# Reordering VectorE's work on a block, and dropping a GpSimd wait, in the weighted sweeps of a graph network

### What does this kernel compute?

```python
h = jax.nn.relu(edge_feat @ W1 + b1)                 # 32 -> 64; the last layer: 8 -> 64 -> 64, silu
w = (h @ W2 + b2).reshape(e, 4, MUL, MUL)            # MUL = 8
w_000, w_011, w_101, w_110 = (w[:, 0], w[:, 1], w[:, 2], w[:, 3])
s = node_attr[:, :MUL]
v = node_attr[:, MUL:].reshape(n, MUL, 3)
s_e = s[src]
v_e = v[src]
m0 = ALPHA * (jnp.einsum('ei,eio->eo', s_e * sh0[:, None], w_000) + C110 * jnp.einsum('eim,em,eio->eo', v_e, sh1, w_110))
m1 = ALPHA * (jnp.einsum('ei,em,eio->eom', s_e, sh1, w_011) + jnp.einsum('eim,eio->eom', v_e * sh0[:, None, None], w_101))
out0 = jax.ops.segment_sum(m0, dst, num_segments=n)
out1 = jax.ops.segment_sum(m1.reshape(e, MUL * 3), dst, num_segments=n).reshape(n, MUL, 3)
```

### What does the change do?

In GpSimd's program the wait for `w_ready` at every second block goes. In VectorE's program the products with the scalar weights (`to_s`, the last read of the bank, which signals `w_used`) move ahead of the fold of `v_v` into `prod`; the fold goes behind the vector product from `sums`, and the reduction of `to_s` comes last and carries `msg_ready`. The wait ahead of the first of them becomes one lower, since it now needs `scaled` alone, and the vector product's wait for `sums` stands directly behind the reduction that makes `sums`.

```diff
--- before.py
+++ after.py
@@ -580,8 +580,6 @@
                 turns = Turns(pool, k)
                 with turns.flat() as g:
                     for s in range(SLOTS):
-                        if s % PAIR == 0:
-                            pool.wait_ge(w_ready, g * SLOTS + (s + 1))
                         hold(pool, loaded[s], (g + 1) * 32, started)
                         for t in range(TILES):
                             pool.indirect_dma_start(rows[s][:, t, :], None, table,
@@ -798,20 +796,20 @@
                             if s == 0:
                                 bases = win.bases(i * SLOTS)
                             add_window(n, banks[s % 2], bases[s])
-                            dve.wait_ge(vec, n * VEC + 4)
-                            dve.tensor_tensor(
-                                prod[s][:, :, MUL:MUL + V_V].rearrange("p t (o i) -> p t o i", i=MUL // 2),
-                                v_v[:, :, :, 0:MUL // 2], v_v[:, :, :, MUL // 2:], ALU.add)
+                            dve.wait_ge(vec, n * VEC + 3)
                             dve.tensor_tensor(to_s[:, :, :, :], w_s,
                                               scaled[:, :, None, 0:2 * MUL].broadcast_to([P, TILES, MUL, 2 * MUL]),
                                               ALU.mult).then_inc(w_used, 1)
                             dve.tensor_reduce(sums[:, :, :], s_v[:, :, :, :], AX, ALU.add).then_inc(vec, 1)
-                            dve.wait_ge(w_used, n + 3)
-                            dve.tensor_reduce(prod[s][:, :, 0:MUL], to_s[:, :, :, :], AX, ALU.add)
                             dve.wait_ge(vec, n * VEC + 5)
                             dve.tensor_tensor(prod[s][:, :, MUL + V_V:].rearrange("p t (o m) -> p t o m", m=3),
-                                              sums[:, :, :, None].broadcast_to([P, TILES, MUL, 3]), harm,
-                                              ALU.mult).then_inc(msg_ready, 1)
+                                              sums[:, :, :, None].broadcast_to([P, TILES, MUL, 3]), harm, ALU.mult)
+                            dve.tensor_tensor(
+                                prod[s][:, :, MUL:MUL + V_V].rearrange("p t (o i) -> p t o i", i=MUL // 2),
+                                v_v[:, :, :, 0:MUL // 2], v_v[:, :, :, MUL // 2:], ALU.add)
+                            dve.wait_ge(w_used, n + 3)
+                            dve.tensor_reduce(prod[s][:, :, 0:MUL], to_s[:, :, :, :], AX, ALU.add)\
+                               .then_inc(msg_ready, 1)
                     win.next_window(p)
                 dve.sem_inc(w_used, PAIR)
 
```

### Where does the old version spend its time?

One profiled execution on the slowest core, in us unless ns is written; L12 is line 12 of the kernel. 1 busy time (PEld: TensorE's weight loads), 2 busy tenths in 40 slices (PEclk: granted clock), 3 DMA queues, 4 the chain that ended last, 5 costly groups with the idle time before them and its releaser, 6 DMA issues. The chain is left out here.

```text
span 14659.9 us, 303219 instructions
## 1 busy us (share of the span) xinstructions
PE 12422.4 (85%) x89467; PEld 9314.8 (64%) x89467; DVE 12169.1 (83%) x24377; ACT 5829.3 (40%) x12984; POOL 9120.7 (62%) x9516
## 2 busy tenths in 40 slices
PE   7999899888877877777777799799788888888888
PEld 4666666655567777777777677677555555555555
DVE  7999999999977777777777579579698988888897
ACT  2222222222234444444444576476433333333333
POOL 6777777777757777777777100100277777777775
PEclk6666666666655555555555599789787777777777
DMA  1111111111111111111111365365211111111111
GB/s 42 28 28 28 28 28 28 28 28 28 28 20 20 20 20 20 20 20 20 20 20 20 121 230 195 127 226 199 73 18 18 18 18 18 18 18 18 18 18 18
DMA packets 1127468, 699.79 MB, mean 48 GB/s; under 512 B 853602, under 2 KB 1063245, under 8 KB 1126862
## 3 DMA queue, kind: packets, MB, share of 16 engines
q1 hardware_dynamic: 823208, 542.05, 12.9%
q0 software_dynamic: 304160, 156.34, 6.8%
HBM read 681.29 MB, written 16.07 MB: 48 GB/s over the span
## 5 line engine op out<-in xcount | busy, mean ns | idle before, releaser
L587 POOL DMA_INDIRECT weighted_rows<-x_after_convolved,weighted_idx x3140 | 3029.1, 965 | 1118.8 <-issue 920.6
L587 POOL DMA_INDIRECT weighted_rows<-in_x,weighted_idx x3140 | 3033.7, 966 | 1032.2 <-issue 913.8
L933 POOL DMA_INDIRECT coupled_rows<-x_after_weighted,coupled_idx x3125 | 2949.1, 944 | 961.7 <-issue 950.1
L704 ACT ACTIVATE weighted_weights_ps<-weighted_seeds 128x1344 f32<-128x1344 f32 x1263 | 1632.4, 1293 | 3569.8 <-DVE weighted_to_s L805 3506.7
L944 PE MATMUL coupled_win<-coupled_onehot,coupled_prod 128*125 128x64 f32 x12500 | 2484.8, 390 | 665.0 <-DVE coupled_prod L1137 664.7
L615 PE MATMUL weighted_weights_ps<-weighted_w_out,weighted_hidden 64*128 64x256 f32 x10096 | 2355.7, 550 | 809.8 <-ACT weighted_weights_ps L704 799.5
L944 PEld LDWEIGHTS coupled_win<-coupled_onehot,coupled_prod 128*125 128x125 f32 x12500 | 2430.1, 305 | 703.9 <-DVE coupled_prod L1137 703.6
L626 PEld LDWEIGHTS weighted_weights_ps<-weighted_onehot,weighted_prod 128*128 128x128 f32 x12560 | 2071.3, 253 | 753.4 <-issue 745.8
L615 PEld LDWEIGHTS weighted_weights_ps<-weighted_w_out,weighted_hidden 64*128 64x128 f32 x10096 | 1504.2, 262 | 1278.6 <-issue 1181.5
L626 PE MATMUL weighted_weights_ps<-weighted_onehot,weighted_prod 128*128 128x64 f32 x12560 | 2270.4, 346 | 0.0
L794 DVE TENSOR_TENSOR weighted_v_v<-weighted_weights_ps,weighted_scaled 128x320 f32<-128x320 f32 x3768 | 1954.8, 574 | 0.0
(11 more groups left out here) (230 smaller groups left out, 15533.1 us busy)
## 6 DMA issues: line engine op xcount, KB each, us to landing
cells_src<-cell_sources SPq DMA_DIRECT2D x496, 800.0 KB
weighted_feat<-in_ef SPq DMA_DIRECT2D x635, 80.0 KB
weighted_rows<-in_x,weighted_idx POOLq DMA_INDIRECT x3140
weighted_rows<-x_after_convolved,weighted_idx POOLq DMA_INDIRECT x3140, 2.3
coupled_rows<-x_after_weighted,coupled_idx POOLq DMA_INDIRECT x3125, 2.3
weighted_idx<-in_src_blocks SPq DMA_DIRECT2D x1264, 2.5 KB
weighted_sh<-in_sh SPq DMA_DIRECT2D x1264, 10.0 KB
coupled_sh<-in_sh SPq DMA_DIRECT2D x630, 22.5 KB
```

The costliest lines, as they stand in the source:

```text
L587: pool.indirect_dma_start(rows[s][:, t, :], None, table, bass.IndirectOffsetOnAxis(ap=idx[s][:, t:t + 1].bitcast(U32), axis=0))\
L704: nc.scalar.activation(banks[bank][:, 0:WIN_AT + WINDOW], seeds[:, :], ACT.Copy).then_inc(seeded, 1)
L933: pool.indirect_dma_start(rows[s][:, t, :], None, table, bass.IndirectOffsetOnAxis(ap=idx[s][:, t:t + 1].bitcast(U32), axis=0))\
```

### How fast was the old version?

| | us |
|---|---|
| time, median of 3 (14,555.26 to 14,630.72) | 14,575.92 |
| the profiled execution's own time | 14,662.11 |
| its span | 14,659.9 |
| PE busy / PE weight loads | 12,422.4 / 9,314.8 |
| DVE busy | 12,169.1 |
| ACT busy | 5,829.3 |
| POOL busy | 9,120.7 |

### Faster or slower?

Run time went up by 1.5%.

The changed kernel took 14,813.24 us (median of 4 runs, 14,751.57 to 14,847.65) against 14,590.27 us before (4 runs, 14,555.26 to 14,630.72): ratio 1.0147, 95% interval 1.0111 to 1.0182. It is slower by about 1.5%. The profiled execution took 14,813.67 us. (The ratios in this document, with their intervals, are estimates from the single runs and not quotients of the two medians, from which they differ by up to 0.2%.)

What follows compares the result with a forecast made beforehand. The prediction took GpSimd's gathers as the pacer of both weighted sweeps, the only parts to change. Its sum was 14,576 - 50 - 15 - 35 = about 14,480 us, range 14,370 to 14,600.

Steps and rivals of the forecast that it cites:

- The term that failed: VectorE in the weighted sweeps: freeing a bank one fold (0.65 us) earlier shortens its stalls for weights, counted as 15 us back.
- GpSimd's gathers pace both sweeps: Both weighted sweeps: 3,140 gathers at 0.94 us plus 0.30 us of issue make 3,894 us at the least in each.
- the wait directly behind the reduction: VectorE, each block: a wait gained behind the reduction it needs, an estimated 0.1 us a block, hidden by idle time.
- The dropped wait of GpSimd: GpSimd, mostly last sweep: without its wait for weights (71.6 us), rows are fetched during stalls; 50 us counted back.
- The fold and the gathers: Weighted sweeps: the moved fold starts some 0.2 us behind a gather, so fewer gathers are slowed; 35 us back of 150.
- The rival that was named: Short product and fold start just ahead of each block's gather, holding each 0.3 us: 14,760 us; chance of slower 0.10.

### Why was the prediction wrong: TensorE's clock, which the earlier release took down?

The prediction was 14,480 us, in a range of 14,370 to 14,600 us, faster; measured were 14,813 us, 1.5% slower. The main cause: VectorE's new order releases the PSUM bank one 0.65 us fold earlier, and in the last sweep, where TensorE was busy 85% of the time, that leaves TensorE's clock at its lower level far longer. The granted clock of that sweep fell from 0.79 to 0.69 and the sweep, from its first to its last gather, grew from 4,053 to 4,314 us.

- **The term that failed had the wrong sign.** The prediction counted the earlier release as a gain of 15 us, by shorter stalls of VectorE for weights. Exchanging the fold and the products in the kernel before, and nothing else, took the last sweep to 4,318 us at a clock of 0.68, and the kernel 2.0% above the one before. VectorE's waits for weights rose from 93 (235 us) to 158 (522 us), in 3,700 us of that sweep, with the whole change. The step treated TensorE's speed as given. It is not: the same weights and scatter of one block take 5.4 us at the lower clock and 3.0 us at the higher one. A pair of blocks wholly at the lower clock takes 15.5 to 15.7 us in either kernel, for 11.8 us wholly at the higher one, and the changed kernel had 99 such pairs of 293 where before there were 31.
- **Another pacer in the last sweep.** The prediction let GpSimd's gathers pace both sweeps, so that little could be lost elsewhere. That held for the first. In the last the gathers' idle time grew from 1,119 to 1,373 us, and in 3,700 us of that sweep GpSimd stood 301 us for loads whose slots VectorE had to free, while VectorE stood for TensorE's weights.
- **The clock is cause and not by-product.** With three redundant matmuls per pair of blocks added to the changed kernel, its last sweep fell to 3,950 us at a clock of 0.91, and the whole to 14,496 us, 0.9% under the kernel before (14,662 us beside it). The same matmuls in the kernel before raised its clock to 0.92 and left its time where it was (14,658 us, ratio 0.9997). So with the clock up in both, the change makes the kernel faster by some 160 us, the way that was forecast. The clock page of the Trainium skill, "TensorE: Matmul & The Clock Gate", section "HAM oscillation — how this bites in real kernels", says that a loop in which TensorE waits for a DMA in every turn can fall back to the slow clock in every turn; here the wait that comes again is for a seeded bank, and this case's traces agree in part. The clock fell some 160 times over the 314 pairs of blocks of the last sweep before, about every second pair; after the change it fell some 100 times and stayed down 26 us each time in place of 10.6, so the loss came of longer falls and not of more.
- **A second, smaller part of the order costs too.** With the release put back where it had been but the rest of the new order kept, the kernel was still 0.56% slower than before and its last sweep took 4,183 us at a clock of 0.74. What stays in that kernel is the wait directly behind the reduction of `sums` and a reduction as the block's last operation. The prediction called the wait an estimated 0.1 us a block, hidden by idle time. Its size was right (the fastest twentieth of the last sweep's blocks took up to 5.75 us, before up to 5.63 us). Whether it or the new end of the block costs the 130 us that are left was not separated, nor why the clock follows.
- **The dropped wait of GpSimd.** Predicted 50 us; taken alone it gave 14,587 us against 14,599 us before, ratio 0.9988 with an interval that holds 1. The waits had been there (71.6 us), but VectorE stood for weights three times as long (235.3 us), and rows that come sooner hardly shorten that: in 3,500 us of the last sweep it stood 229.9 us before and 212.4 us with the wait gone alone. A gain up to 0.3%, 44 us, lies within the interval.
- **The fold and the gathers: right in its mechanism, small in its size.** The prediction read from two rows that a gather which starts inside the fold takes 1.41 us in place of 0.94 us, and that the move would set the fold 0.2 us behind a gather. It did in the first sweep: in the timeline a gather starts at 2,004.47 us and the fold at 2,004.72 us. The gathers' mean fell from 966 to 944 ns and that sweep by 71 us, twice the 35 us counted for both sweeps. In the last sweep, which TensorE paces, the mean stayed (965 and 967 ns).
- **The rival that was named** gave 14,760 us, near the measured time, by another way: every gather held by the short product and the fold. That did not happen; the first sweep's gathers took 944 ns in the mean. The nearness is luck.

Left open: why the clock, once down, stays down longer with the earlier release. With the whole new order and a release later than before by some 0.7 us (signalled at the moved fold) the last sweep had a clock of 0.75 and still took 4,298 us; there TensorE waited 2.7 us each time for a seeded bank, for 1.9 us before, and over groups of eight blocks at the same granted clock (0.75 to 0.80) a pair took 13.6 us, for 12.8 us before, so part of that time is a cost of its own and not the clock's. No run exchanged the fold and the products while it kept the release where it was, so that the release and not the fold's new place is the cause rests on the gathers of that sweep, which took 964 ns for 965 with the exchange alone. Also open is the stretch between the sweeps, which the change doesn't touch: it took 6,449 us before and 6,400 us after, and lay between 6,388 and 6,480 us over the kernels run here, so differences of up to some 90 us between two single profiles can come of that stretch and say nothing of the change.

### What carries over to other kernels?

Before a signal that TensorE waits for is moved, in a stage where TensorE is busy most of the time (here 85%), read its granted clock by stage: if it lies between the two levels, the stage's time can depend on how much of it runs at the upper one, and here an earlier signal lowered that. In such a stage test the clock directly, by a few redundant matmuls where TensorE has slack; here they turned a loss of 1.5% into a gain of 0.9%. And an order that is good in one sweep may be bad in another of the same code: the new one saved 71 us in the first and cost 261 us in the last.

### What did the hardware show that was not expected?

- Useless work made a kernel faster: with three redundant matmuls a pair the changed kernel went from a ratio of 1.0147 to one of 0.9906, with a granted clock of 0.91 for 0.69 in the last sweep.
- The time of the gathers follows the place of one VectorE operation. In the changed kernel, the kernel before, the one with only the fold and the products exchanged, and the changed one with the fold directly behind the reduction of `sums`, the first sweep took 3,928, 4,000, 4,040 and 4,102 us with gathers of 944, 966, 979 and 1,000 ns in the mean. The last less the first is 56 ns times 3,140 gathers, 176 us, and the sweeps differ by 174 us. The "GPSIMD Engine Reference" of the Trainium skill, section "Specifications", says that GpSimd shares its SBUF interfaces with VectorE and contends with VectorE instructions that have two SBUF inputs; the fold is one, and the trace agrees: before, a gather that started inside the fold took 1.41 us, others 0.94 us.
- A wait directly behind the operation that it waits for costs VectorE about 0.12 us. In the changed kernel's first sweep:

```profile
2004.01 0.47 DVE L803 TENSOR_REDUCE weighted_sums<-weighted_s_v 128x40 f32<-128x320 f32 x1
...
2004.47 0.94 POOL L585 DMA_INDIRECT weighted_rows<-in_x,weighted_idx  x1 [0.30 <-issue]
2004.52 0.28 DVE L805 TENSOR_TENSOR weighted_prod<-weighted_sums,weighted_sh 128x120 f32<-128x120 f32 x1
2004.72 0.65 DVE L807 TENSOR_TENSOR weighted_prod<-weighted_v_v 128x480 f32<-128x480 f32 x1
```

The fold (L807) starts behind the gather, clear of it. The product at L805, which waits for the reduction at L803, begins 0.04 us behind its end. The fold, which has no wait ahead of it, begins 0.08 us ahead of the product's end. The wait thus costs about 0.12 us here.
